# Head-softmax attention: the sum over heads shared between ScalarE, an adding DMA and GpSimd

### What is the reference?

```python
def _L0_attn_b_ref(x, Wq, bq, Wk, bk, Wv, bv, Wo, bo):
    H, D = 16, E // 16
    q = (x @ Wq.T + bq).reshape(B, S, H, D)
    k = (x @ Wk.T + bk).reshape(B, S, H, D)
    v = (x @ Wv.T + bv).reshape(B, S, H, D)
    scores = jnp.einsum('bqnd,bknd->bnqk', q, k) / jnp.sqrt(jnp.float32(D))
    attn = jax.nn.softmax(scores, axis=1)
    out = jnp.einsum('bnqk,bknd->bnqd', attn, v)
    return out.transpose(0, 2, 1, 3).reshape(B, S, E) @ Wo.T + bo
```

### Which lines change?

The exponentials are now stored head by head in another order (four heads of each step lie side by side), in a ring of six. ScalarE copies six of the first eight heads (slots) of a unit into `half`, and a DMA that SyncE issues copies the other two. GpSimd issues one DMA that adds the last eight heads into `half`, and one unit later adds four of the eight sums to the other four; TensorE adds the four slabs that are left, where it added six. Denominators and weighing come four units behind the scores, where they came two behind. VectorE weighs ten heads (it was twelve), GpSimd six (it was four). The waits of SyncE for its transfers of queries and keys move to before the next transfer; three pairs of semaphores are merged.

```diff
-    LAG, RING = 2, 4
-    ON_DVE = 3
-    SLABS = (0, 1, 4, 5, 6, 7)
+    LAG, RING, SUMS = 4, 6, 4
+    ON_DVE = 10
+    BY_DMA = 2
+    ALL = B * NQ * BT
+    SLABS = range(NH // 4)
...
+        def exps(unit, h):
+            return 3 * unit + 2 if h == 1 else max(3 * unit, 1)
+        def copies(unit):
+            return 3 * unit + (4 if unit < ALL - 1 else 3)
...
+            def copy_heads(unit):                                  # SyncE
+                sp.wait_ge(ex_ready, ONE + exps(unit, 1))
+                sp.wait_ge(copied, ONE + unit * 16)
+                if unit >= SUMS:
+                    sp.wait_ge(den_ready, ONE + 1 + unit - SUMS + 1)
+                sp.dma_start(half[:, unit % SUMS, 0:BY_DMA, :], ex[:, unit % RING, 0:BY_DMA, :]).then_inc(copied, 16)
...
-            def sum_heads(unit, kt):                               # GpSimd
-                e, hf = ex[:, kt % RING, :, :], half[:, kt % 2, :, :]
-                ch = Chain(pool, pool_chain, unit)
-                pool.wait_ge(ex_ready, ONE + 2 * unit + 2)
-                pool.wait_ge(den_ready, ONE + unit)
-                ch.link(pool.tensor_tensor(hf, e[:, 0:8, :], e[:, 8:16, :], ALU.add))
-                pool.tensor_tensor(hf[:, 0:2, :], hf[:, 0:2, :], hf[:, 2:4, :], ALU.add).then_inc(quarter_ready, 1)
+            def add_halves(unit):
+                pool.wait_ge(ex_ready, ONE + copies(unit))
+                pool.wait_ge(copied, ONE + (unit + 1) * 16)
+                pool.dma_start(half[:, unit % SUMS, :, :], ex[:, unit % RING, 8:16, :], accum_op=ALU.add).then_inc(summed[unit % 2], 16)
+            def add_quarters(unit):
+                pool.wait_ge(summed[unit % 2], (unit // 2 + 1) * 16)
+                hf = half[:, unit % SUMS, :, :]
+                pool.tensor_tensor(hf[:, 0:4, :], hf[:, 0:4, :], hf[:, 4:8, :], ALU.add).then_inc(quarter_ready, 1)
...
-                e = ex[:, kt % RING, :, :].rearrange("p (g a) q -> p g a q", a=GH)[:, :, ON_DVE, :]
+                e = ex[:, unit % RING, ON_DVE:NH, :]               # weigh_rest, GpSimd
...
+            for step in range(ALL + LAG):
+                if step >= LAG:
+                    weigh_rest(step - LAG)
+                if 0 < step <= ALL:
+                    add_halves(step - 1)
+                if 1 < step <= ALL + 1:
+                    add_quarters(step - 2)
...
+            def copy_heads(unit):                                  # ScalarE
+                act.wait_ge(ex_ready, ONE + exps(unit, 1))
+                act.activation(half[:, unit % SUMS, BY_DMA:8, :], ex[:, unit % RING, BY_DMA:8, :], ACT.Copy).then_inc(ex_ready, 1)
...
-                        act.activation(ex[:, kt % RING, :, h * QS:(h + 1) * QS],
-                                       score[:, h, :, :].rearrange("p k (a w) -> p (k a) w", a=NH // 2),
+                        act.activation(ex[:, unit % RING, :, h * QS:(h + 1) * QS].rearrange("p (a g) w -> p g a w", g=NG),
+                                       score[:, h, :, :].rearrange("p k (g a w) -> p (k g) a w", a=GH, w=QS),
                                        ACT.Exp, scale=SCALE / ASCALE ** 2).then_inc(ex_ready, 1)
+                        if h == 0 and unit > 0:
+                            copy_heads(unit - 1)
...
-                e = ex[:, kt % RING, :, :].rearrange("p (g a) q -> p g a q", a=GH)[:, :, 0:ON_DVE, :]
+                e = ex[:, unit % RING, 0:ON_DVE, :]                # weigh, VectorE
```

More of the change, by code:

```diff
@@ L739, in head_softmax_attention @@
         ex = m.sb("ex", [P, RING, NH, P])
-        half = m.sb("half", [P, 2, NH // 2, P])
+        half = m.sb("half", [P, SUMS, NH // 2, P])
         recip = m.sb("recip", [P, 2, P])
@@ L744, in head_softmax_attention @@
         stats = m.sb("stats", [P, 6])
-        stats_done, mv_done = m.sem("stats_done", "dve"), m.sem("mv_done", "dve")
+        stats_chain = m.sem("stats_chain", "dve")
         q_ready, q_high, q_low = m.sem("q_ready", "pe"), m.sem("q_high", "act"), m.sem("q_low", "dve")
@@ L757, in head_softmax_attention @@
         out_ready, added = m.sem("out_ready", "pe"), m.sem("added", "dve")
-        pool_chain = m.sem("pool_chain", "pool")
+        summed = [m.sem(f"summed{i}") for i in range(2)]
+        copied = m.sem("copied", "sp")
         std, rstd = m.sb("std", [P, NT]), m.sb("rstd", [P, NT])
         xn = m.sb("xn", [P, 2, TB, E])
-        var_ready, std_ready, rstd_ready = m.sem("var_ready", "dve"), m.sem("std_ready", "act"), m.sem("rstd_ready", "dve")
+        rstd_chain, std_ready = m.sem("rstd_chain", "dve"), m.sem("std_ready", "act")
         xn_ready, turned_ready = m.sem("xn_ready", "dve"), m.sem("turned_ready", "pe")
@@ L790, in _, with write_q, place_q @@
             m.start(sp, "sp")
-            def place_q(n):
+            def copy_heads(unit):
[4 more added lines that the diff above has]
+                sp.dma_start(half[:, unit % SUMS, 0:BY_DMA, :], ex[:, unit % RING, 0:BY_DMA, :]).then_inc(copied, 16)
+            def write_q(n):
                 sp.wait_ge(q_low, ONE + n + 1)
                 sp.dma_start(q_dram[:, :, :], parts_q[:, :, :]).then_inc(q_written, 16)
+            def place_q(n):
                 sp.wait_ge(q_written, ONE + (n + 1) * 16)
@@ L799, in place_q, with write_k, place_k @@
                     sp.dma_start(HB[rows, n % 2, n4:NH:GH, :], by_row[rows, :, :]).then_inc(q_placed, 16)
-                sp.wait_ge(q_placed, ONE + (n + 1) * (READS_Q * 16))
-            def place_k(n, buf, kt):
+            def write_k(n):
                 sp.wait_ge(k_low, ONE + n + 1)
                 sp.dma_start(k_dram[:, :, :], parts_k[:, :, :]).then_inc(k_written, 16)
+            def place_k(n, buf, kt):
                 sp.wait_ge(k_written, ONE + (n + 1) * 16)
                 sp.dma_start(GR[:, buf, :, kt * P:(kt + 1) * P], k_dram.rearrange("(g r) s c -> (r s) g c", g=NG)).then_inc(k_placed, 16)
-                sp.wait_ge(k_placed, ONE + (n + 1) * 16)
             def clear_values(buf):
@@ L820, in _ @@
             sp.wait_ge(q_zeroed, ONE + 16)
+            write_q(0)
             place_q(0)
             clear_values(1)
[L823 to L828, removed]
+            for unit in range(ALL):
+                n, kt = divmod(unit, BT)
+                b, q = divmod(n, NQ)
+                copy_heads(unit)
+                if n < LAST and kt == 1:
+                    sp.wait_ge(q_placed, ONE + (n + 1) * (READS_Q * 16))
+                    write_q(n + 1)
+                if n < LAST and kt == 2:
+                    place_q(n + 1)
+                if b < B - 1 and kt == 4:
+                    sp.wait_ge(k_placed, ONE + (HALVES + n) * 16)
+                    write_k(HALVES + n)
+                if b < B - 1 and kt == 5:
+                    place_k(HALVES + n, (b + 1) % 2, q)
         @block.gpsimd
@@ L843, in weigh_rest @@
-            def weigh_rest(unit, kt):
+            def add_halves(unit):
[6 more added lines that the diff above has]
+                pool.tensor_tensor(hf[:, 0:4, :], hf[:, 0:4, :], hf[:, 4:8, :], ALU.add).then_inc(quarter_ready, 1)
@@ L845, in weigh_rest @@
+            def weigh_rest(unit):
                 pool.wait_ge(copy_ready, ONE + unit + 1)
-                e = ex[:, kt % RING, :, :].rearrange("p (g a) q -> p g a q", a=GH)[:, :, ON_DVE, :]
-                pool.tensor_tensor(e, e, recip[:, kt % 2, :][:, None, :].broadcast_to([P, NG, P]),
+                e = ex[:, unit % RING, ON_DVE:NH, :]
+                pool.tensor_tensor(e, e, recip[:, unit % 2, :][:, None, :].broadcast_to([P, NH - ON_DVE, P]),
                                    ALU.mult).then_inc(rest_ready, 1)
[L850 to L861, removed]
+            for step in range(ALL + LAG):
[5 more added lines that the diff above has]
+                    add_quarters(step - 2)
         @block.tensor
@@ L893, in attend @@
                     n4, g = divmod(i, NG)
-                    if i == HH:
+                    if i == ON_DVE:
                         pe.wait_ge(rest_ready, ONE + unit + 2)
@@ L897, in attend @@
                     at = n * VSLOT + VSLOT - D - n4 * D
-                    last = pe.matmul(outp[g * 32:(g + 1) * 32, 0:P], vs[:, buf * BT + kt, at:at + 32], ex[:, kt % RING, n, :],
+                    last = pe.matmul(outp[g * 32:(g + 1) * 32, 0:P], vs[:, buf * BT + kt, at:at + 32], ex[:, unit % RING, i, :],
                                      start=(kt == 0 and n4 == 0), stop=(kt == BT - 1 and n4 == GH - 1), skip_group_check=True)
@@ L908, in take_maximum, with denominator_of @@
                 last.then_inc(shifted, 1)
-            def denominator_of(unit, kt):
+            def denominator_of(unit):
                 pe.wait_ge(quarter_ready, ONE + unit + 1)
@@ L914, in denominator_of @@
                 for i, k in enumerate(SLABS):
-                    last = pe.matmul(den[:, 0:P], c["ident"][:, :], half[:, kt % 2, k, :], start=(i == 0), stop=(i == len(SLABS) - 1))
```

(50 more changed lines are left out.)

### What did one profiled run look like?

The page is one execution under the profiler, slowest core; times in us unless marked ns, Lnnn a source line. Parts: engine busy times, 40 slices in busy tenths (PEclk is TensorE's granted clock), DMA queues, the critical chain, the costliest instruction groups (busy, mean ns, idle before and its releaser), DMA issues. The chain is left out here.

```text
span 2012.4 us, 54448 instructions
## 1 busy us (share of the span) xinstructions
PE 1915.1 (95%) x21688; PEld 1273.7 (63%) x21688; DVE 1715.0 (85%) x2601; ACT 1241.3 (62%) x2217; POOL 1547.4 (77%) x1180
## 2 busy tenths in 40 slices
PE   5998899999699999999999999999999998999998
PEld 3666644444367777777777777777777776544443
DVE  6776688886689999999999999999999997788876
ACT  4566456666466666666666666666666665566665
POOL 5255365656199999999999999999999997556565
PEclk8999799999799999999999999999999999799999
DMA  6744278564400000000000000000000000587762
GB/s 162 196 101 96 48 140 152 132 127 86 140 13 14 10 17 10 14 14 11 17 10 14 14 12 16 10 14 14 8 8 6 10 6 2 100 156 152 126 139 52
DMA packets 119886, 118.97 MB, mean 59 GB/s; under 512 B 50641, under 2 KB 82273, under 8 KB 118897
## 3 DMA queue, kind: packets, MB, share of 16 engines
q1 hardware_dynamic: 114112, 112.89, 25.9%
q10 hardware_dynamic: 5520, 2.60, 0.5%
HBM read 96.95 MB, written 18.55 MB: 57 GB/s over the span
## 5 line engine op out<-in xcount | busy, mean ns | idle before, releaser
L1099 DVE TENSOR_REDUCE head_shift<-head_score 128x64 bf16<-128x1024 f32 x512 | 624.1, 1219 | 81.8 <-PE head_score L883 69.8
L1056 ACT ACTIVATE head_ex<-head_score 128x1024 f32<-128x1024 f32 x512 | 524.7, 1025 | 185.3 <-PE head_score L905 183.5
L840 POOL TENSOR_TENSOR head_half<-head_ex 128x1024 f32<-128x1024 f32 x256 | 604.8, 2363 | 40.6 <-ACT head_ex L1056 40.6
L1355 POOL TENSOR_TENSOR ffn_sw<-ffn_sg,ffn_wide 128x512 f32<-128x512 f32 x256 | 325.0, 1269 | 218.7 <-ACT ffn_sg L1466 203.3
L1106 DVE TENSOR_TENSOR head_ex<-head_ex,head_recp 128x1536 f32<-128x1536 f32 x256 | 446.7, 1745 | 5.2 <-ACT head_recp L1028 5.2
L915 PE MATMUL head_den<-head_half,c_ident 128*128 128x128 f32 x3072 | 387.3, 276 | 2.5 <-POOL head_half L841 2.5
L915 PEld LDWEIGHTS head_den<-head_half,c_ident 128*128 128x128 f32 x3072 | 365.1, 193 | 6.0 <-POOL head_half L841 2.6
L847 POOL TENSOR_TENSOR head_ex<-head_ex,head_recip 128x512 f32<-128x512 f32 x256 | 329.0, 1285 | 22.6 <-ACT head_recip L1030 14.6
L905 PE MATMUL head_score<-head_shift,c_identb 128*128 128x512 bf16 x1024 | 310.0, 384 | 18.0 <-DVE head_shift L1099 12.0
L883 PE MATMUL head_score<-att_b_HB,att_b_GR 96*128 96x256 f16 x2048 | 311.5, 274 | 0.5 <-ACT head_ex L1056 0.5
L898 PE MATMUL head_outp<-head_ex,att_b_vs 128*32 128x128 f32 x8192 | 277.1, 276 | 0.0
(11 more groups left out here) (264 smaller groups left out, 2468.3 us busy)
## 6 DMA issues: line engine op xcount, KB each, us to landing
ffn_wide<-pair_weights SPq DMA_DIRECT2D x256, 256.0 KB, 9.7
band_v_windows<-a_values SPq DMA_DIRECT2D x24, 192.0 KB, 4.6
att_b_vs<-in_zero_f SPq DMA_DIRECT2D x2, 2176.0 KB, 10.2
a_keys<-band_parts_k SPq DMA_DIRECT2D x12, 295.5 KB, 2.5
att_a_HB<-a_keys SPq DMA_DIRECT2D x48, 73.9 KB
a_queries<-band_parts_q SPq DMA_DIRECT2D x12, 271.5 KB, 3.0
att_a_GR<-a_queries SPq DMA_DIRECT2D x12, 271.5 KB
b_queries<-head_parts_q SPq DMA_DIRECT2D x32, 96.0 KB, 1.6
```

The source lines that it names most:

```text
L840: ch.link(pool.tensor_tensor(hf, e[:, 0:8, :], e[:, 8:16, :], ALU.add))
L1056: act.activation(ex[:, kt % RING, :, h * QS:(h + 1) * QS], score[:, h, :, :].rearrange("p k (a w) -> p (k a) w", a=NH // 2), ACT.Exp, scal ...
L1099: dve.tensor_reduce(shift[:, h, :], score[:, h, :, :].rearrange("p k (a w) -> p w k a", a=NH // 2), AX.XY, ALU.max, negate=True).then_inc( ...
L1355: pool.tensor_tensor(sw[:, unit % 2, :], sg[:, unit % 2, :], wide[:, k % 2, i, :], ALU.mult).then_inc(sw_ready, 1)
```

### What were the times without the change?

| | before |
|---|---|
| median of 3 runs | 2012.96 us |
| profiled execution, its own time | 2014.26 us |
| span of its profile | 2012.4 us |
| PE busy in the span | 1915.1 us, 95% |
| DVE busy | 1715.0 us, 85% |
| POOL busy | 1547.4 us, 77% |
| ACT busy | 1241.3 us, 62% |
| bytes moved by DMA | 118.97 MB, mean 59 GB/s |

### What was expected?

The prediction took GpSimd's own work to bound the attention, with VectorE next. From 2013 us, 256 units x 0.26 us = 67 us less and about 8 us more drain gave 1954 us, range 1900 to 2110.

### What happened to the run time?

Faster: a run takes 2.6% less time than it did.

The changed kernel takes 1961.97 us (median of 4 runs, 1953.95 to 1963.92); the kernel before took 2012.9 us beside it. The ratio is 0.974, with a 95% interval of 0.9712 to 0.9768: 51 us, or 2.6%, less. The profiled execution has a span of 1962.1 us against 2012.4. The runs after scatter by 0.5%, those before by 0.03%.

What follows compares the result with a forecast made beforehand.

Steps and rivals of the forecast that it cites:

- the step that GpSimd's own work sets the pace: Attention, before the change: GpSimd, busy 288.15 of 300 us, sets the pace at 4.46 us a unit, VectorE next.
- the new pace: Attention after the change: 4.2 us a unit, 256 units x 0.26 us = 67 us less.
- the four matmuls: TensorE's denominator sum in the attention: four of its twelve matmuls are shed; no time was given.
- GpSimd's new work: GpSimd in the attention: 3.1 us of adding and weighing plus 0.9 to 1.1 us issuing the DMA, 4.1 a unit.
- the DMA's landing: Adding DMA in the attention: must land within about 5.8 us of issue, as GpSimd waits every second step; weakest term.
- The drain: End of the attention: two units longer, about 8 us more.
- The rival, DMA as the limit at 5.7 us a unit: Attention's DMA: 1.18 MB a unit at 208 GB/s, 5.7 us, kernel about 2320 us; chance of slower 0.29.
- VectorE and ScalarE: Attention: VectorE's weighing falls from 1745 to about 1480 ns, unit 3.9 us; ScalarE gains a 0.83 us copy, unit 3.8.

Runs made afterwards that it cites:

- the reordering: Changed kernel with GpSimd adding a unit's quarters one step later, ahead of its next adding DMA: 2233.11 us, ratio 1.11 against the kernel before.

### Why was the prediction right in its size and wrong in its reason?

The forecast was 1954 us; measured were 1962, so 51 us of gain where 59 were forecast. The size came out, but partly by luck: the step that GpSimd's own work sets the pace failed, and two errors in the new pace cancelled.

**That GpSimd set the pace before.** This failed. It was read from GpSimd's busy time, 288 of 300 us. With 1.1 us a unit taken from GpSimd in the kernel before, a quarter of its work, the kernel took 2008.4 us against 2011.1: nothing to speak of. GpSimd's list needed 4.36 us a unit (2.44 + 0.68 + 1.24 from start to start where it waits for nothing), 0.1 us less than the pace. The pace of 4.46 us was that of a loop: TensorE's list, in which twelve matmuls for the denominator stand ahead of the scores for VectorE's next maximum, and VectorE's maximum, which came late behind its weighing. The profile before showed it: TensorE, which the prediction did not weigh at all in naming the limit, was busy for 295.4 of 300 us, more than GpSimd or VectorE, and waited for GpSimd's sums once in 256 units. The Trainium skill, in "Perfetto Trace Analysis", section "Identifying the Most-Contended Engine", takes the occupancy of GpSimd as a fair measure of how close it is to its limit. The trace agrees that 96% was close to GpSimd's own limit, since with four matmuls taken from TensorE the kernel ran at GpSimd's 4.36 us; it was still not what set the pace.

**What brought the gain.** The main cause is that the change shortened both sides of that loop and, at the same time, relieved GpSimd, which stood 0.1 us below it. With only four of the twelve matmuls taken from the kernel before it took 1986.7 us, 25 us less; with only VectorE's weighing cut to nine heads 1987.3 us, also 25 us less; with the twelve matmuls back in the changed kernel 1989.1 us, 27 us more. Each of the first two cuts is enough to break the loop, and both runs then stop at GpSimd's 4.36 us a unit. So the 25 us are the distance from the old pace to GpSimd's, and not the worth of each cut. The prediction named the four matmuls in passing and gave them no term in its sum. To go lower all three engines had to be relieved, because with the old work TensorE's list stops at 4.33 us, VectorE's at 4.30 and GpSimd's at 4.36: with four matmuls and half of GpSimd's first add taken away together the kernel took 1968.6 us, 18 us below the four matmuls alone, where VectorE's twelve heads held it. With the changed kernel's VectorE put back to twelve heads it took 1978.7 us, 17 us more.

**GpSimd's new work.** Forecast were 3.1 us of adding and weighing and 0.9 to 1.1 us for issuing the DMA, 4.1 in all. The recorded means are 1918 + 1388 ns and 982 ns for the issue, but these spans overlap. From start to start the weighing takes 1.76 us, the add 1.24 and the issue 0.60 where nothing delays the next add: 3.6 us, so the work was put 0.5 us too high, 0.3 to 0.5 us of it in the issue.

**The new pace.** Forecast 4.2 us, measured 4.22 us. The prediction took it for GpSimd's work alone; the DMA's landing was called harmless up to 5.8 us. That bound fits the old pace and not the new one. GpSimd issues one adding DMA per unit and, before its add, waits for the one issued in the unit before. So two units take at least one landing, an add and a weighing, and with the forecast durations 5.8 us of landing makes (5.8 + 1.3 + 1.8) / 2 = 4.45 us a unit. In the timeline of the changed kernel a DMA issued at 999.84 released its add at 1005.28, 5.44 us later, the weighing started at 1006.52 and the next issue but one at 1008.28: 8.44 us for two units, 4.22 each. At a pace of 4.2 us only 5.4 us are free from the issue to the add, and the DMA, with a median landing of 5.1 us and up to 6.4, used them up. So 3.6 us of work and 0.6 us of delay made the 4.2 us that was forecast as work: two errors that cancelled. With half of the adding DMA left out it landed after 3.5 us and the kernel took 1929.8 us, 32 us less. After the change GpSimd with its DMA does set the pace; and 4.46 us was a measured number whatever its cause.

**The drain.** Forecast were 8 us more, for two more units in flight. The maxima over the heads, first and last start, before and after:

```profile
L1099 DVE TENSOR_REDUCE head_shift<-head_score x512: 1189/1224/1227, 546.6 to 1688.2; 128x64 bf16<-128x1024 f32 x171
```

```profile
L1136 DVE TENSOR_REDUCE head_shift<-head_score x512: 1190/1224/1227, 547.9 to 1627.5; 128x64 bf16<-128x1024 f32 x171
```

From the start of the last maximum to the last copy of the output there are 13.2 us before (1688.2 to 1701.4) and 23.9 us after (1627.5 to 1651.4): 10.7 us more. The two more units alone do not make it: with only the longer lag the drain was 15.3 us. The maxima themselves take 1141.6 us before and 1079.6 after. 62.0 less 10.7, and less 1.3 us for a later start, is 50 us, the difference of the two spans.

**The rival, DMA as the limit at 5.7 us a unit.** It did not come. Its rate, 208 GB/s when full, was read between 380 and 440 us, which was taken for the preparation of the attention; the lines of that stretch are those of the first feed-forward layer (`ffn_sw`, `ffn_up`), and the units of the attention run from 547 to 1701 us, not from 400 to 1540. The rate was near all the same: the changed kernel moves 169 GB/s at a share of 0.81, 209 when full. What failed is that both operands of the add were counted as moved bytes. The DMA engines are busy for 0.81 of 4.22 us, 3.4 us a unit. Per byte an add took them 1.7 times as long as a plain copy, less than twice.

**VectorE and ScalarE.** VectorE's weighing was forecast at 1480 ns and took 1478, its whole unit at 3.9 us and took 3.94. ScalarE's copy was forecast at 0.83 us and took 0.835, but its unit, forecast at 3.8 us, is busy for 3.5, as the copy's recorded span overlaps its neighbours. With the weighing put back at twelve and four heads VectorE became the limit and the kernel took 1978.7 us. The longer lag alone, in the kernel before, gave 2015.6 us, 4 us more. In the changed kernel it gives the denominator's longer way two more units; no run took it away there.

### What carries over to other kernels?

A busy share near 100% names a candidate, not the limit: ask who waits for that engine's results. Where nobody does, taking its work away buys nothing (3 us here). Where three engines stand within 0.2 us of each other and of the pace, cutting one lays bare the next, and two cuts that each give 25 us may both be stopped by the same third engine. Where recorded spans overlap, read an engine's work from start to start: 3.6 us here, where the spans say 3.9 and the sum of the means 4.3. When a step of one engine's list is deferred by a unit, walk the dependences once round before running: here the reordering that took away a delay of 0.6 us closed a loop of 5.27 us.

### What did the runs show of the hardware?

An adding DMA of 512 KB from SBUF to SBUF lands 5.1 us after its issue, one of 256 KB after 3.5 us, with plain copies of 128 KB beside them that take 3.4 and 2.0 us. The two points give 1.9 us fixed and 1.6 us for each 262,144 bytes, 164 GB/s, as an estimate, since the load differs too. The Trainium skill, in "DMA: Bandwidth & Descriptors", section "Anatomy of one DMA", puts the fixed part of a DMA that GpSimd issues at about 2.0 us and the rest at 436 GB/s. For 512 KB that gives 3.2 us, an estimate from that page's figures: the fixed part is near the 1.9 us estimated here, the rate does not hold for the adding DMA, which took 5.1 us. The Trainium skill, in "Collectives: The Full Stack", section "The bandwidth ceiling: the fold count and why AG ≠ RS ≠ AR", says of reduce-scatter that its add in the DMA engines costs not by its arithmetic but by its two source reads; no run here separates reads from arithmetic.

In the changed kernel the queue of adding DMAs moved 134.23 MB in 36.2% of 16 engines' span, 189 GB/s while busy. The queue of plain DMAs moved 33.6 MB more than before in 107 us more of busy time (32.0% of 1962 less 25.9% of 2012), 315 GB/s. Per byte the add took the DMA engines 1.7 times as long. This takes it that the other plain transfers cost as much as before; some landed later beside the adding DMA (`b_queries` after 2.6 us where it was 1.6), so 1.7 is an estimate.

An add on GpSimd that follows the issue of a DMA is recorded as starting before the issue's span ends (at 1000.45 us, where the issue runs from 999.84 for 0.85) and then lasts 1.56 us, against 1.26 us when it starts after a wait (at 1005.28 us; 128 x 512, f32). In both cases the next instruction starts 1.24 us later. The issue of an adding DMA holds GpSimd's list for 0.6 us, though its recorded span has a mean of 982 ns.
